# Twelve products with the C row on GpSimd instead of eight, in the scan of a Mamba block on eight cores

## The chip, the cores and the metric

The kernel runs on the 8 cores of one Trainium2 chip. Two cores share one of the four images of the batch: both run the whole first block and the whole of the following attention layer, and each writes one half of the image at the end. No data passes between cores. The time is the device time of the slowest core in microseconds (us).

## The reference, cut to what matters

The network is a chain of four residual layers. The change touches the first one, a Mamba block in four branches (the image read by rows, by columns and along both diagonals), each with 192 inner channels, 16 states and 1024 tokens:

```python
dt = softplus(dbl[..., :12] @ dtw.T + dtb)
Bm, Cm = dbl[..., 12:28], dbl[..., 28:44]
A = -exp(alog)
def step(s, inp):                       # over 1024 tokens
    xt, dtt, bt, ct = inp
    dA = exp(dtt[:, :, None] * A)
    s = s * dA + (dtt * xt)[:, :, None] * bt[:, None, :]
    return s, einsum('bds,bs->bd', s, ct)
y = ys + xh * dsk                       # then y * silu(z), and a projection
...
x = x + mamba(gn(x)); x = x + attn(gn(x)); x = x + nat(gn(x)); x = x + nat(gn(x))
```

For one channel tile and one state this is: a decay `exp(dt * A)`, a product `dt*x * B`, a first-order scan over the tokens, a product of the scan with the C row, and a sum over the 16 states.

## The kernel before, in words

Each core works through the four branches in two turns of two branches. A tile holds 64 channels of one branch in partitions 0 to 63 and the same 64 channels of the other branch in partitions 64 to 127, so there are 2 turns x 3 tiles = 6 tiles, and 6 x 16 states = 96 **steps** (`g` = 0 to 95). A step handles one state of one tile, on 128 partitions x 1024 tokens in float32:

- SyncE (SP) loads the B row of the step, spread over the partitions, into one of 3 buffers `m_brep` (L353); a load waits until GpSimd has used that buffer, three steps earlier.
- GpSimd (POOL) makes `dBx = dtx * brep` (L929) into one of 4 buffers; it waits until the scan four steps earlier is done.
- ScalarE (ACT) makes the decay `m_dA` in PSUM, in halves of 512 tokens in a ring of 3 (L722). Six steps (14, 15, 31, 32, 65, 66, the list `AHEAD`) take theirs from SBUF instead, from `m_dAx` (L736), so that ScalarE can do three whole-tile SiLUs meanwhile. GpSimd's product of the step three after the first of each pair (17, 34, 68: `HELD`) is held until the pair's scans are done.
- VectorE (DVE) scans: L1062 in one piece, L1065 and L1069 in two halves, L1058 where the decay lies in `m_dAx`. The result lies in one of 4 buffers `m_hst`.
- The scan is multiplied by the C row. As a rule TensorE (PE) spreads the C row over the partitions in PSUM (`m_crep`, two bf16 matmuls, L489) and VectorE multiplies in place (L1038), one step behind its scan. In the steps of the list `POOL_C` SP loads the C row from DRAM into one half of `m_dAx` (L347), and GpSimd multiplies (L918), behind its own `dBx` of three steps later.
- TensorE sums the product into `m_acc` with a matmul with the identity (L506); a scan waits for the sum of four steps earlier.

Each engine's order is written out by hand in loops over `g`; tables of step numbers say what else an engine does in which step: softplus pieces on GpSimd (L892, L896, L900, L903) in steps 22 to 25, 44 to 47, 54 to 57 and 72 to 75, two subtractions of the C matrix on GpSimd (L910) in steps 43 and 48, and projections and convolutions on TensorE. In a step of `POOL_C`, `replicate` returns at once, and TensorE's sum of that step, which waits for GpSimd, is issued behind the next step's other matmuls and ahead of the spreading of the step after it. A C row that GpSimd uses must not be written over while an `AHEAD` step needs `m_dAx`, so both sides wait for each other (in `load_c` and `decay_ahead`). After step 95 the kernel gates, projects, stores and gathers the four branches and goes on with the attention layers.

Of the kernel before, what the change touches and what calls it, by code (L numbers as in the profile page):

```python
# [65 lines left out]
HALVES = [(g, h) for g in range(STEPS) if g not in AHEAD for h in range(2)]  # L66
FIRST = {g: q for q, (g, h) in enumerate(HALVES) if h == 0}
SPLITS = [g for g in FIRST if FIRST[g] % DA_RING == DA_RING - 1]
POOL_C = [40, 61, 81, 84, 87, 90, 93, 94]
STORE_AT, CHI_AT, CAST64_AT, CAST96_AT, SUB_AT = 44, 40, 42, 47, {43: 0, 48: 1}  # L70


# [39 lines left out]
def mamba(nc, d, kept):  # L112
    x1, ident, gdev, eps = kept.x1, kept.ident, kept.gdev, kept.eps
    with ExitStack() as ctx:
# [167 lines left out]
        def place(g):  # L282
            i, s = divmod(g, NS)
            return i, s, i // TILES, i % TILES
# [4 lines left out]
        def dve_products(g):  # L289
            return g - len([c for c in POOL_C if c < g])  # L290

# [6 lines left out]
        def _(sp):  # L298
# [37 lines left out]
            def load_c(c):  # L336

                k = POOL_C.index(c)
                _, s, t, _ = place(c)
                used = [a for a in AHEAD if a < c]  # L340
                if used:
                    sp.wait_ge(scan_done, used[-1] + 1)
                if k >= 2:
                    sp.wait_ge(hC_pool, k - 1)
                sp.wait_ge(c_out[t], 16)
                for q in range(2):
                    sp.dma_start(dAx[LO * q:LO * q + LO, k % 2, :],  # L347
                                 d["bc"][t, BC + q * NS + s].partition_broadcast(LO)).then_inc(csb_in[k % 2], 16)

            def load_b(g):  # L350
                _, s, t, _ = place(g)
                for q in range(2):
                    sp.dma_start(brep[LO * q:LO * q + LO, g % R_RING, :],  # L353
                                 d["bc"][t, q * NS + s].partition_broadcast(LO)).then_inc(brep_in[g % R_RING], 16)
# [8 lines left out]
            for g in range(R_RING, STEPS):  # L363
# [4 lines left out]
                load_b(g)  # L368
                if g - 1 in POOL_C:
                    load_c(g - 1)  # L370
# [9 lines left out]
        def _(pe):  # L380
# [96 lines left out]
            def replicate(g):  # L477

                _, s, t, _ = place(g)
                if s == 0:  # L480
                    pe.wait_ge(ccast_done, 2 * (t + 1))
                    pe.wait_ge(pick_done, 1)
                    pe.wait_ge(gat_done, 2)
                if g in POOL_C:
                    return
# [7 lines left out]
            def total(g):  # L493

                i, s, t, j = place(g)
                if s == 0:
                    if i:
                        pe.wait_ge(gated, i)
                    else:
                        pe.wait_ge(relu_done, 2)  # L500
                if g in POOL_C:
                    pe.wait_ge(hC_pool, POOL_C.index(g) + 1)
                else:
# [1540 lines left out]
```

## Time and profile before

| what | value |
|---|---|
| time, median of 3 runs | 578.77 us (574.32 to 580.72) |
| time of the profiled execution | 580.09 us |
| its span, slowest core (5) | 578.2 us |
| VectorE busy | 429.7 us, 74% |
| TensorE busy | 501.2 us, 87% |
| GpSimd busy | 341.5 us, 59% |
| ScalarE busy | 293.9 us, 51% |
| scans, first to last | 53.4 to 397.9 us |

The span is the time from the first to the last instruction of one core; the execution's own time has 1.9 us more around it. Busy shares are means over the whole span, and the scans are its middle part: what bounds them is read from that stretch alone. The lists of instructions in order of time give, for each group, its start, its length, the engine, the line, output and inputs, the number of instructions, and in brackets how long the engine sat idle before it and what ended that.

### The profile page before, as it was taken

The page shows a single profiled execution, that of the slowest core. Times are in us where ns is not written, and L with a number is a line of the kernel's source. Part 1 is how long each engine was busy: PE and PEld are TensorE (multiplying, and loading weights), DVE is VectorE, ACT ScalarE, POOL GpSimd, SP SyncE. Part 2 cuts the span into 40 slices and gives each one's busy share as a digit, 9 for nine tenths or more (in the row PEclk, how much of TensorE's full clock was granted, in tenths as well). Part 3 has the DMA queues.
Part 4 walks back from the last instruction along what each step waited for, and adds up shares of the span by engine and source line. Part 5 has one row for each costly group of instructions (what it writes and reads, how often), then busy time and mean ns, then how long its engine had stood idle before and what let it go on. Part 6 is the DMA issues. An engine that isn't in the chain of part 4 may idle for free. (4 is left out here: it accounts for less than half of the span.)

```text
span 578.2 us, 6958 instructions; the slowest of 8 cores (568.6 to 578.2 us)
## 1 busy us (share of the span) xinstructions
PE 501.2 (87%) x2410; PEld 267.1 (46%) x2410; DVE 429.7 (74%) x425; ACT 293.9 (51%) x553; POOL 341.5 (59%) x225
## 2 busy tenths in 40 slices
PE   5896699989988966799979676988999999998996
PEld 3432233323333322266223222544867777886894
DVE  2557699999999988789999999997244437542541
ACT  1558553865474482564577443552026518752363
POOL 3157799789867889889749998994510033000400
PEclk9897699999999999689989999999999999998889
DMA  8326765776685854745856479980342000000000
GB/s 196 91 51 140 183 155 135 166 163 150 140 177 145 212 140 110 180 112 152 179 141 163 125 186 217 222 213 3 108 148 84 0 3 2 2 1 1 2 2 15
DMA packets 23571, 66.70 MB, mean 115 GB/s; under 512 B 6288, under 2 KB 8272, under 8 KB 23280
## 3 DMA queue, kind: packets, MB, share of 16 engines
q1 hardware_dynamic: 22640, 64.69, 46.0%
q0 software_dynamic: 896, 1.57, 1.4%
q8 instruction: 19, 0.31, 0.2%
q14 instruction: 16, 0.13, 0.1%
HBM read 63.56 MB, written 1.90 MB: 113 GB/s over the span
## 5 line engine op out<-in xcount | busy, mean ns | idle before, releaser
L929 POOL TENSOR_TENSOR m_dBx<-m_dtx,m_brep 128x1024 f32<-128x1024 f32 x95 | 224.2, 2377 | 45.2 <-DMA m_brep<-bc 27.2
L506 PE MATMUL m_acc<-m_hst,ident 128*128 128x512 f32 x384 | 187.8, 614 | 8.0 <-DVE m_zs L1043 3.4
L722 ACT ACTIVATE m_dA<-m_dt,m_aneg 128x512 f32<-128x512 f32 x180 | 119.0, 684 | 120.3 <-DVE m_hst L1062 90.6
L1062 DVE TENSOR_TENSOR_SCAN m_hst<-m_dA,m_dBx 128x1024 f32<-128x1024 f32 x60 | 136.8, 2280 | 10.3 <-ACT m_dA L722 8.0
L506 PEld LDWEIGHTS m_acc<-m_hst,ident 128*128 128x128 f32 x384 | 74.0, 196 | 76.6 <-issue 50.5
L1038 DVE TENSOR_TENSOR m_hst<-m_hst,m_crep 128x1024 f32<-128x1024 f32 x88 | 105.2, 1196 | 2.7 <-PE m_crep L489 2.7
L489 PE MATMUL m_crep<-m_cpart,m_pick 128*128 128x512 bf16 x176 | 54.8, 394 | 44.8 <-DVE m_hst L1038 39.8
L1616 POOL COPY t_xw<-t_xnp 97x100 f32<-97x100 f32 (+2 forms) x66 | 15.9, 294 | 101.3 <-DVE t_xnp L1742 101.3
L489 PEld LDWEIGHTS m_crep<-m_cpart,m_pick 128*128 128x128 bf16 x176 | 11.7, 98 | 106.7 <-DVE m_hst L1038 76.5
L1069 DVE TENSOR_TENSOR_SCAN m_hst<-m_dA,m_hst,m_dBx 128x512 f32<-128x512 f32 x30 | 38.5, 1283 | 1.2 <-ACT m_dA L722 0.2
L1065 DVE TENSOR_TENSOR_SCAN m_hst<-m_dA,m_dBx 128x512 f32<-128x512 f32 x30 | 36.4, 1214 | 3.8 <-POOL m_dBx L929 3.8
L1672 ACT ACTIVATE t_pr<-t_sc,t_nmx 128x100 f32<-128x100 f32 (+3 forms) x78 | 28.8, 372 | 4.5 <-DVE t_nmx L1819 4.4
L1380 PE MATMUL t_ps_t<-ident 128*128 128x128 f32 x172 | 28.6, 319 | 0.0
L883 POOL DMA_INDIRECT m_fe<-tok,m_idx x16 | 17.1, 1071 | 18.4 <-DMA tok<-m_dt 14.4
L1380 PEld LDWEIGHTS t_ps_t<-ident 128*128 128x128 f32 x172 | 24.8, 222 | 2.6 <-issue 1.7
L420 PE MATMUL m_work<-m_seq,m_wconv 97*64 97x512 f32 x96 | 25.9, 618 | 0.0
L1695 ACT COPY t_pT<-t_ps_t 100x512 f32<-100x512 f32 (+3 forms) x22 | 11.4, 520 | 23.6 <-PE t_ps_t L1540 23.6
L918 POOL TENSOR_TENSOR m_hst<-m_hst,m_dAx 128x1024 f32<-128x1024 f32 x8 | 18.8, 2355 | 1.9 <-DVE m_hst L1069 1.2
L517 PEld LDWEIGHTS m_work<-m_wout,m_zs 128*128 128x128 f32 x84 | 15.3, 200 | 9.5 <-issue 6.8
L517 PE MATMUL m_work<-m_wout,m_zs 128*128 128x192 f32 x84 | 17.4, 340 | 1.1 <-DVE m_zs L1082 0.8
L1566 PE MATMUL t_ps_s<-t_pT,t_vk 100*32 100x64 f32 (+8 forms) x300 | 14.4, 220 | 2.3 <-ACT t_pT L1695 2.3
L1058 DVE TENSOR_TENSOR_SCAN m_hst<-m_dAx,m_dBx 128x1024 f32<-128x1024 f32 x6 | 16.4, 2742 | 0.0
(275 smaller groups left out, 714.3 us busy)
## 6 DMA issues: line engine op xcount, KB each, us to landing
m_brep<-bc SPq DMA_DIRECT2D x192, 256.0 KB, 4.8
m_dAx<-bc SPq DMA_DIRECT2D x16, 256.0 KB, 5.3
t_table<-in_table SPq DMA_DIRECT2D x1, 1526.0 KB, 9.5
m_cw<-in_convw SPq DMA_DIRECT2D x2, 672.0 KB, 7.1
t_table<-in_table SPq DMA_DIRECT2D x1, 1045.5 KB, 11.7
m_cres<-m_bcs SPq DMA_DIRECT2D x6, 128.0 KB, 3.6
feat<-m_fe SPq DMA_DIRECT2D x4, 192.0 KB, 2.0
m_hst<-in_w_in SPq DMA_DIRECT2D x1, 672.0 KB, 5.4
```

What stands on the lines that cost most here:

```text
L420: mm = pe.matmul(dst[LO * i:LO * i + LO], wconv[:, i, n, LO * j:LO * j + LO], seq[:, 2 * t + i, n + HALF * h:n + HALF * (h + 1)], start=n ...
L489: mm = pe.matmul(half(crep, h), pick[:, s, :, :].rearrange("p i m -> p (i m)"), half(cpart[:, t, :], h), start=True, stop=True)
L506: mm = pe.matmul(half(acc, h), ident[:, :], half(hst[:, g % H_RING, :], h), start=s == 0, stop=s == NS - 1)
L517: mm = pe.matmul(out[:, q * 2 * C:(q + 1) * 2 * C], y[:, j, bass.ts(2 * n + q, P)], wout[:, t, j, :], start=j == tiles[0], stop=j == tiles ...
L722: nc.scalar.activation(dA_half(q), half(dt[:, i % DT_RING, :], h), ACT.Exp, scale=aneg[:, t, j, s:s + 1]).then_inc(dA_done, 1)
L929: pool.tensor_tensor(dBx[:, g % B_RING, :], dtx[:, i % DTX_RING, :], brep[:, g % R_RING, :], ALU.mult).then_inc(dBx_done, 1)
L1038: dve.tensor_tensor(h, h, crep[:, :], ALU.mult).then_inc(hC_done, 1)
L1062: dve.tensor_tensor_scan(out, dA[:, a:a + L], inp, 0.0, ALU.mult, ALU.add).then_inc(scan_done, 1)
L1065: dve.tensor_tensor_scan(half(out, 0), dA_half(FIRST[g]), half(inp, 0), 0.0, ALU.mult, ALU.add).then_inc(scan_mid, 1)
L1069: dve.tensor_tensor_scan(half(out, 1), dA_half(FIRST[g] + 1), half(inp, 1), out[:, HALF - 1:HALF], ALU.mult, ALU.add).then_inc(scan_done, 1)
L1380: pe.matmul(bank[:, 0:P], ident[:, :], ident[:, :], start=True, stop=True)
L1672: e = nc.scalar.activation(pr[0:rows, n % DEEP, i * nk:(i + 1) * nk], sc[0:rows, n % DEEP, i * nk:(i + 1) * nk], ACT.Exp, bias=nmx[0:rows, ...
```

## The change

Four steps are added to the list of steps whose product with the C row GpSimd makes. Nothing else in the file changes.

```diff
-POOL_C = [40, 61, 81, 84, 87, 90, 93, 94]
+POOL_C = [26, 37, 40, 58, 61, 78, 81, 84, 87, 90, 93, 94]
```

In each of steps 26, 37, 58 and 78 this takes one product off VectorE and two spreading matmuls off TensorE, puts one product on GpSimd's queue three steps later, puts two loads of a C row on SP's queue, and moves TensorE's sum of that step. On GpSimd's queue, the first new product stands between `dBx` of steps 29 and 30, the second between 40 and 41 (three steps ahead of L910):

```order
 L929 TENSOR_TENSOR m_dBx<-m_dtx,m_brep 128x1024
 L903 TENSOR_TENSOR m_dtx<-m_dt,m_xh 128x1024
-L929 TENSOR_TENSOR m_dBx<-m_dtx,m_brep 128x1024 x18
+L929 TENSOR_TENSOR m_dBx<-m_dtx,m_brep 128x1024 x4
+L918 TENSOR_TENSOR m_hst<-m_hst,m_dAx 128x1024
+L929 TENSOR_TENSOR m_dBx<-m_dtx,m_brep 128x1024 x11
+L918 TENSOR_TENSOR m_hst<-m_hst,m_dAx 128x1024
+L929 TENSOR_TENSOR m_dBx<-m_dtx,m_brep 128x1024 x3
 L910 TENSOR_TENSOR m_cres<-m_cres,m_cpart 128x1024
 L918 TENSOR_TENSOR m_hst<-m_hst,m_dAx 128x1024
```

Eighteen products `dBx` in a row are now broken by two products with the C row. On GpSimd's queue near the end of the scans, the fourth new product stands between `dBx` of steps 81 and 82:

```order
 L929 TENSOR_TENSOR m_dBx<-m_dtx,m_brep 128x1024
 L903 TENSOR_TENSOR m_dtx<-m_dt,m_xh 128x1024
-L929 TENSOR_TENSOR m_dBx<-m_dtx,m_brep 128x1024 x9
+L929 TENSOR_TENSOR m_dBx<-m_dtx,m_brep 128x1024 x6
+L918 TENSOR_TENSOR m_hst<-m_hst,m_dAx 128x1024
+L929 TENSOR_TENSOR m_dBx<-m_dtx,m_brep 128x1024 x3
 L918 TENSOR_TENSOR m_hst<-m_hst,m_dAx 128x1024
 L929 TENSOR_TENSOR m_dBx<-m_dtx,m_brep 128x1024 x3
```

From there to the end GpSimd has such a product after every third `dBx`. On TensorE's queue at steps 25 to 28 (L506 sums, L420 is the convolution of the second turn, L489 the spreading):

```order
 L506 MATMUL m_acc<-m_hst,ident 128x512 x2
 L420 MATMUL m_work<-m_seq,m_wconv 64x512 x2
-L489 MATMUL m_crep<-m_cpart,m_pick 128x512 x2
-L506 MATMUL m_acc<-m_hst,ident 128x512 x2
-L420 MATMUL m_work<-m_seq,m_wconv 64x512 x2
-L489 MATMUL m_crep<-m_cpart,m_pick 128x512 x2
-L506 MATMUL m_acc<-m_hst,ident 128x512 x2
-L420 MATMUL m_work<-m_seq,m_wconv 64x512 x2
+L506 MATMUL m_acc<-m_hst,ident 128x512 x2
+L420 MATMUL m_work<-m_seq,m_wconv 64x512 x2
+L489 MATMUL m_crep<-m_cpart,m_pick 128x512 x2
+L420 MATMUL m_work<-m_seq,m_wconv 64x512 x2
```

The spreading of step 26 is gone, and the sum of step 26 has moved behind the convolution of step 27.

## Rows read from the trace of the kernel before

**Rows 1.** Busy time by engine in two stretches, with TensorE's granted clock, core 5.
```profile
core 5: us, PE busy (x) PEld busy (x) DVE busy (x) ACT busy (x) POOL busy (x), PEclk, DMA share, GB/s
93.00:208.00 115.00, 106.03 (x298) 36.23 (x296) 112.11 (x77) 67.98 (x93) 94.13 (x40) 1.00 0.73 167
235.00:250.00 15.00, 12.88 (x23) 5.84 (x24) 12.24 (x9) 10.00 (x15) 11.32 (x6) 0.54 0.84 186
```

**Rows 2.** VectorE's waits from 93 to 400 us: total, times, longest, core 5.
```profile
DVE m_hst L1062 <- ACT m_dA L722: 6.8, 3, 3.8
```

**Rows 3.** Span and granted clock by core.
```profile
core 0: 575.0 us, clock 0.954
core 2: 578.1 us, clock 0.965
core 5: 578.2 us, clock 0.955
```

**Rows 4.** VectorE in order of time, around step 61, core 5.
```profile
284.96 1.19 DVE L1038 TENSOR_TENSOR m_hst<-m_hst,m_crep 128x1024 f32<-128x1024 f32 x1
286.08 1.22 DVE L1065 TENSOR_TENSOR_SCAN m_hst<-m_dA,m_dBx 128x512 f32<-128x512 f32 x1
...
288.53 2.26 DVE L1062 TENSOR_TENSOR_SCAN m_hst<-m_dA,m_dBx 128x1024 f32<-128x1024 f32 x1
```

**Rows 5.** GpSimd in order of time, products of steps 61 to 67, core 5.
```profile
282.27 4.68 POOL L929 TENSOR_TENSOR m_dBx<-m_dtx,m_brep 128x1024 f32<-128x1024 f32 x2 [3.90 <-DMA m_brep<-bc]
286.90 2.36 POOL L918 TENSOR_TENSOR m_hst<-m_hst,m_dAx 128x1024 f32<-128x1024 f32 x1
289.21 4.70 POOL L929 TENSOR_TENSOR m_dBx<-m_dtx,m_brep 128x1024 f32<-128x1024 f32 x2
294.47 2.35 POOL L929 TENSOR_TENSOR m_dBx<-m_dtx,m_brep 128x1024 f32<-128x1024 f32 x1 [0.57 <-DMA m_brep<-bc]
```

**Rows 6.** Loads of B rows (page) and the two issues of a C row (SP).
```profile
m_brep<-bc SPq DMA_DIRECT2D x192, 256.0 KB, 4.8
...
271.39 1.15 SPq L347 DMA_DIRECT2D m_dAx<-bc  x2
```

**Rows 7.** GpSimd in order of time, products of steps 29 to 33, core 5.
```profile
155.22 2.35 POOL L929 TENSOR_TENSOR m_dBx<-m_dtx,m_brep 128x1024 f32<-128x1024 f32 x1 [0.82 <-DMA m_brep<-bc]
159.00 4.67 POOL L929 TENSOR_TENSOR m_dBx<-m_dtx,m_brep 128x1024 f32<-128x1024 f32 x2 [1.43 <-DMA m_brep<-bc]
164.73 4.68 POOL L929 TENSOR_TENSOR m_dBx<-m_dtx,m_brep 128x1024 f32<-128x1024 f32 x2 [1.05 <-DVE m_hst L1062]
```

**Rows 8.** VectorE in order of time, scans of steps 31 and 32, core 5.
```profile
169.06 2.50 DVE L1058 TENSOR_TENSOR_SCAN m_hst<-m_dAx,m_dBx 128x1024 f32<-128x1024 f32 x1
171.49 1.19 DVE L1038 TENSOR_TENSOR m_hst<-m_hst,m_crep 128x1024 f32<-128x1024 f32 x1
172.60 2.28 DVE L1058 TENSOR_TENSOR_SCAN m_hst<-m_dAx,m_dBx 128x1024 f32<-128x1024 f32 x1
```

**Rows 9.** GpSimd in order of time, steps 42 to 48, core 5.
```profile
197.72 4.66 POOL L929 TENSOR_TENSOR m_dBx<-m_dtx,m_brep 128x1024 f32<-128x1024 f32 x2 [2.22 <-DMA m_brep<-bc]
204.21 2.14 POOL L910 TENSOR_TENSOR m_cres<-m_cres,m_cpart 128x1024 f32<-128x1024 f32 x1 [1.83 <-ACT m_cpart L694]
...
229.52 2.13 POOL L910 TENSOR_TENSOR m_cres<-m_cres,m_cpart 128x1024 f32<-128x1024 f32 x1
```

**Rows 10.** ScalarE in order of time, ahead of the decay of step 48, core 5.
```profile
231.69 1.04 ACT L700 CAST m_cpart<-m_cres 32x1024 bf16<-32x1024 f32 x1 [5.28 <-POOL m_cres L910]
```

**Rows 11.** VectorE, scans of steps 65 and 66, core 5.
```profile
295.13 3.84 DVE L1058 TENSOR_TENSOR_SCAN m_hst<-m_dAx,m_dBx 128x1024 f32<-128x1024 f32 x1
...
301.15 2.27 DVE L1058 TENSOR_TENSOR_SCAN m_hst<-m_dAx,m_dBx 128x1024 f32<-128x1024 f32 x1
```

**Rows 12.** Core 0: VectorE's scan of step 65, GpSimd's products of steps 65 to 67.
```profile
290.93 3.08 DVE L1058 TENSOR_TENSOR_SCAN m_hst<-m_dAx,m_dBx 128x1024 f32<-128x1024 f32 x1
...
287.16 9.00 POOL L929 TENSOR_TENSOR m_dBx<-m_dtx,m_brep 128x1024 f32<-128x1024 f32 x3
```

**Rows 13.** Core 2: the same scan and products.
```profile
294.60 4.39 DVE L1058 TENSOR_TENSOR_SCAN m_hst<-m_dAx,m_dBx 128x1024 f32<-128x1024 f32 x1
...
289.80 7.04 POOL L929 TENSOR_TENSOR m_dBx<-m_dtx,m_brep 128x1024 f32<-128x1024 f32 x3
```

**Rows 14.** Core 2: GpSimd at steps 83 and 93, VectorE's last product.
```profile
353.80 4.66 POOL L929 TENSOR_TENSOR m_dBx<-m_dtx,m_brep 128x1024 f32<-128x1024 f32 x2 [2.15 <-DMA m_brep<-bc]
...
397.29 4.65 POOL L918 TENSOR_TENSOR m_hst<-m_hst,m_dAx 128x1024 f32<-128x1024 f32 x2
...
403.34 1.22 DVE L1038 TENSOR_TENSOR m_hst<-m_hst,m_crep 128x1024 f32<-128x1024 f32 x1 [3.09 <-PE m_crep L489]
```

**Rows 15.** Core 5: GpSimd's last product.
```profile
395.83 2.34 POOL L918 TENSOR_TENSOR m_hst<-m_hst,m_dAx 128x1024 f32<-128x1024 f32 x1 [1.21 <-DVE m_hst L1069]
```

## The prediction, as it was put on record

> **What bounds the kernel now.** I read the page's busy shares first, then the busy time by stretch, because the shares average over unlike parts. In the stretch from 93 to 208 us, which is steps 10 to 41, VectorE is busy 112.11 of 115.00 us and GpSimd 94.13 [rows 1]. VectorE sets the pace there, and GpSimd is the engine with the least room after it. The list of VectorE's waits shows where something else takes over: three waits for the decay from ScalarE, 6.8 us together, the longest 3.8 [rows 2]. That longest one is step 48. The spans by core come last: cores 2 and 5 are level at 578.1 and 578.2 us, core 0 has 575.0 [rows 3], so an effect has to reach both of the slow ones to count.
>
> **The price of one move.** On VectorE a product starts at 284.96 and the next scan at 286.08; at step 61, whose product is already on GpSimd, scan follows scan, 286.08 to 288.53 [rows 4]. A product out of the queue therefore frees 286.08 - 284.96 = 1.12 us. Four of them make 4.5 us, if nothing takes them back. On GpSimd each adds 2.36 us [rows 5], 9.4 us in all, which cost nothing only as long as GpSimd was idle or ahead there. TensorE loses two matmuls a step; I cost that at nothing, since it only gives TensorE room. SP issues two more loads, 1.15 us [rows 6], behind a B load and ahead of the next one, which waits for a `dBx` at least 2.35 us later; that queue hides it. The C row's traffic can delay the B loads behind it: the only such case ahead of step 48 is the C row of step 40, and there GpSimd waits 2.22 us for its B row [rows 9]. So I bound it by 0 and 2.2 us of GpSimd's time, wherever GpSimd has no lead.
>
> **Step 26.** GpSimd ends `dBx` of step 29 at 157.57 and idles 1.43 us [rows 7]. The new product takes 157.6 to 159.9, so `dBx` of step 30 comes 0.9 us late and ends at 162.3. That end lets SP issue the B load of step 33: half a pair of issues and 4.8 us [rows 6] put its arrival at 162.3 + 0.6 + 4.8 = 167.7. VectorE, 1.12 us ahead, wants to start the scan of step 31 at 169.06 - 1.12 = 167.9 [rows 8]. That scan reads both inputs from SBUF, and such scans and GpSimd's products exclude each other: it took 2.50 us against 2.28 for the next, and its surplus ends where `dBx` of step 33 does, at 164.73 + 4.68 = 169.41 [rows 7, 8]; step 65 shows the same with 3.84 us [rows 11]. Now both come within 0.3 us of each other. If the scan goes first, `dBx` 33 runs from 170.2 to 172.5, and the scan of step 32, due at 172.60 - 1.12 - 0.22 = 171.3, waits 1.2 us. If GpSimd goes first, scan 31 waits until 170.05, 2.1 us. Against 1.12 + 0.22 (the old overlap) that leaves +0.1 or -0.8 us; if neither meets, +1.3. I take 0, next to the first.
>
> **Step 37.** VectorE gains 1.12, but step 48 waits for ScalarE, ScalarE waits 5.28 us for GpSimd's L910 [rows 10], and GpSimd runs without a gap from the L910 of step 43 at 204.21 to that one at 229.52 [rows 9]. So only an earlier start at 204.21 counts. GpSimd's idle time ahead of it is 2.22 + 1.83 = 4.05 us; the new product takes 2.36, which leaves 1.7 for the gain and for later B loads. The ends are +1.1 (loads unmoved) and 1.7 - 2.2 = -0.5 (loads as late as behind step 40's row). I take 0.3 on core 5 and 0 on core 2, near the middle.
>
> **Step 58.** The new product falls into the 3.90 us that GpSimd waits for step 63's load [rows 5], so from there GpSimd stays where it was, and VectorE comes 1.12 earlier to step 65. On core 5 that scan started at 295.13, behind `dBx` 67 (294.47 to 296.82), and ended at 298.97 [rows 5, 11]. Now it starts at 294.0, ahead of it, and ends at 296.3: 2.7 us earlier. `dBx` 67 then ends at 298.65, 0.2 after scan 66 is due: net 2.5. On core 2 products 65 to 67 ran back to back, 289.80 to 296.84, and the scan sat behind the last [rows 13]; 1.12 earlier it waits for `dBx` 66 only, to 294.5, and slips in ahead of 67, as core 0 shows (three products in 9.00 us, the scan inside them [rows 12]). It ends at 296.7, not 298.99: 2.3. On core 0 the scan already slips in, at the end of `dBx` 66, and gains nothing. Ends: 0 and 2.7.
>
> **Step 78.** GpSimd's wait for step 83's load, 2.15 us on core 2 [rows 14], covers the product but for 0.2. From there core 2 is GpSimd's: its last two products run back to back to 401.94, and VectorE's last product waits 3.09 us behind them [rows 14]; VectorE's gain is worth 0 there. On core 5 GpSimd's last product waited 1.21 us for VectorE [rows 15], so about half arrives: 0.5. Ends: -2.2 (not covered) and +1.1.
>
> **Sum.** Core 5: 0 + 0.3 + 2.5 + 0.5 = 3.3, span 574.9. Core 2: 0 + 0 + 2.3 + 0 = 2.3, span 575.8. Core 0: 0 + 0.3 + 0 + 1.1 = 1.4, span 573.6. The slowest goes from 578.2 to 575.8, 2.4 us. The profiled execution took 580.09, 1.3 above the median of the runs, so **578.77 - 2.4 = 576.4 us**. The ends sum to -0.8 - 0.5 + 0 - 2.2 = -3.5 and 1.3 + 1.1 + 2.7 + 1.1 = 6.2, so 582.3 and 572.6.
>
> **Rivals.**
> - *Step 65 gains nothing.* If GpSimd comes later by what the C row of step 58 delays, the slow cores look like core 0. Then 0.1 is left: 578.7. For it: core 0. Against it: the 3.90 us of cover.
> - *All four gains arrive.* Steps 31 and 32 miss the collision and step 37's gain reaches step 48: 572.6. Against it: 167.7 against 167.9.
> - *GpSimd becomes the bound* from step 81, where it has a product more after every third `dBx`. Its price is 2.36 us less what the load of step 83 still covers. It decides as soon as that load no longer waits, for instance because the new C row has delayed every load alike. On core 2 the end hangs on GpSimd, so 2.2 come on top, and with -0.8 and -0.5 from steps 26 and 37 and the lock of step 65 kept: 578.8 + 3.5 = 582.3, slower than before.
> - *TensorE's clock.* TensorE waits for GpSimd's product in steps 27, 59 and 79. The stretch after its long wait ahead of step 48 has a granted clock of 0.54, which is mostly the lower of its two levels, and VectorE is busy 12.24 of 15.00 us there [rows 1]: 2.8 us lost. One such stretch more on a slow core gives 579.2. Against it: around steps 26 and 58 TensorE has convolutions and projections to do.
> - *Every moved product holds VectorE up.* If GpSimd's product blocked VectorE for its length, a move would cost 2.36 - 1.12 = 1.24, four of them 5.0: 583.8. Against it: beside the product of step 61 (286.90 to 289.26) the scans of 62 and 63 ran at 2.45 and 2.26 us [rows 4, 5], as their decay lies in PSUM. The Trainium skill ("Perfetto Trace Analysis", section "Optimizing Scalar/DVE Operations") warns that the two engines share an SBUF read port, so that moving work between them might not help. By it the time would be this rival's; the trace bears it out at the six `AHEAD` scans only.
>
> **How the numbers follow.** Forecast 0.45, step 65 without gain 0.22, all four 0.14, GpSimd bound 0.10, clock 0.07, every product blocking 0.02. 1% is 5.8 us, about what a measurement of this kernel can tell from no change: the three runs lie 6.4 us apart. Faster by over 1% means under 573.0, which only part of the all-four case with a favourable run reaches: 0.14. Slower by over 1% means over 584.6, which takes the blocking rival or GpSimd's together with the clock: 0.04. The rest, 0.82, is no change. The range reaches from just below the all-four case to most of GpSimd's: 572.0 to 581.0.
>
> **What would show it.** Right: 84 products on VectorE and 12 on GpSimd; scan 65 at about 2.3 to 3.3 us on cores 2 and 5, not 3.8 to 4.4; a longer scan 31 or 32; the L910 of step 43 hardly earlier than 204; GpSimd back to back in the last fifteen steps of core 2. Wrong: scans 31 and 32 both at 2.28 us; scan 65 as before; a new wait of VectorE for `dBx` (L929) anywhere behind step 26, or for the spread row (L489) at steps 28, 60 or 80; a new stretch of lower clock behind step 78.

## The result and the profile after

The change made the kernel slower. The median of 22 runs was 581.84 us (577.18 to 590.72), that of the kernel before beside it 576.40; the ratio is **1.0079, with a 95% interval of 1.0051 to 1.0106**, about 4.5 us; it leaves out disturbed executions, which the medians hold. The forecast was 576.4 us, 572.0 to 581.0. The profiled execution took 579.25 us; its spans are 564.3 to 577.4 us, core 4 the slowest ([rows 3] for before).

The page after, three of its costliest groups and the two kinds of loads. The columns behind the bar are busy time, mean ns, and the engine's idle time just before them with what ended most of it; in the last two lines they are KB of one load and the median time from its issue to its landing, in us:

```profile
L506 PE MATMUL m_acc<-m_hst,ident 128*128 128x512 f32 x384 | 191.2, 623 | 19.5 <-POOL m_hst L918 14.9
...
L1038 DVE TENSOR_TENSOR m_hst<-m_hst,m_crep 128x1024 f32<-128x1024 f32 x84 | 100.5, 1196 | 5.7 <-PE m_crep L489 5.7
...
L918 POOL TENSOR_TENSOR m_hst<-m_hst,m_dAx 128x1024 f32<-128x1024 f32 x12 | 28.2, 2353 | 0.5 <-DVE m_hst L1069 0.5
...
m_brep<-bc SPq DMA_DIRECT2D x192, 256.0 KB, 4.7
m_dAx<-bc SPq DMA_DIRECT2D x24, 256.0 KB, 5.4
```

The moves were made: 84 products on VectorE, 12 on GpSimd. Two waits have grown: TensorE sat idle for 19.5 us ahead of its sums (8.0 on the page of before), 14.9 of them for GpSimd's products, and VectorE's products waited 5.7 us for the spread row (2.7 on the page of before). The latter is one of the signs named as "wrong".

Where the time went is read from the starts of VectorE's scans in the trace, from the scan of one step to that of another, as a mean over the eight cores:

| scans | before | after | difference |
|---|---|---|---|
| 26 to 30 | 13.5 | 12.4 | -1.1, on every core |
| 30 to 33 | 10.3 | 10.7 | +0.4 |
| 37 to 44 | 25.5 | 25.8 | +0.3 |
| 57 to 61 | 13.5 | 12.6 | -0.9, on every core |
| 64 to 67 | 12.6 | 12.5 | -0.1 |
| 77 to 81 | 13.5 | 12.9 | -0.6 |
| 81 to 84 | 10.2 | 13.4 | **+3.2** (10.2 on core 0, 12.1 to 15.3 on the others) |

The large row is step 78's. Core 1, VectorE in order of time; a bracket holds the idle time before the instruction and what ended it:

```profile
347.00 1.20 DVE L1038 TENSOR_TENSOR m_hst<-m_hst,m_crep 128x1024 f32<-128x1024 f32 x1
348.11 2.28 DVE L1062 TENSOR_TENSOR_SCAN m_hst<-m_dA,m_dBx 128x1024 f32<-128x1024 f32 x1
354.12 1.22 DVE L1038 TENSOR_TENSOR m_hst<-m_hst,m_crep 128x1024 f32<-128x1024 f32 x1 [3.73 <-PE m_crep L489]
356.05 1.23 DVE L1043 TENSOR_TENSOR m_zs<-m_acc,m_zs 128x1024 f32<-128x1024 f32 x1 [0.71 <-PE m_acc L506]
357.19 1.21 DVE L1065 TENSOR_TENSOR_SCAN m_hst<-m_dA,m_dBx 128x512 f32<-128x512 f32 x1
```

The product of step 80 waits 3.73 us for its spread row, the gate of the channel tile (L1043, the tile's sums times `silu(z)`) 0.71 more for the sums. On core 1 of the kernel before neither waits:

```profile
351.21 1.19 DVE L1038 TENSOR_TENSOR m_hst<-m_hst,m_crep 128x1024 f32<-128x1024 f32 x1
352.32 1.21 DVE L1043 TENSOR_TENSOR m_zs<-m_acc,m_zs 128x1024 f32<-128x1024 f32 x1
```

TensorE and then GpSimd in the change, core 1, same time:

```profile
344.33 0.59 PE L489 MATMUL m_crep<-m_cpart,m_pick 128*128 128x512 bf16 x2
349.38 3.78 PE L506 MATMUL m_acc<-m_hst,ident 128*128 128x512 f32 x4 [4.46 <-POOL m_hst L918]
352.95 1.06 PE L489 MATMUL m_crep<-m_cpart,m_pick 128*128 128x512 bf16 x2
```

```profile
337.82 2.35 POOL L929 TENSOR_TENSOR m_dBx<-m_dtx,m_brep 128x1024 f32<-128x1024 f32 x1 [1.10 <-DMA m_brep<-bc]
342.37 4.65 POOL L929 TENSOR_TENSOR m_dBx<-m_dtx,m_brep 128x1024 f32<-128x1024 f32 x2 [2.20 <-issue]
346.98 2.35 POOL L918 TENSOR_TENSOR m_hst<-m_hst,m_dAx 128x1024 f32<-128x1024 f32 x1
```

TensorE works in order. It spreads the row of step 79 at 344.33, waits 4.46 us for step 78's product, and only then sums it (two matmuls of the kernel, four records in the trace) and spreads the row of step 80. The product, at 346.98, stands behind the `dBx` of steps 80 and 81, and these had to wait for their B rows: the bracket on core 1 names no releaser, but on the five cores whose landings the trace has, `dBx` of step 80 begins 0.12 us after its B row has landed. Step 78 is the last but one of the 16 states of its tile, so two steps later VectorE's gate needs all the tile's sums: nothing is left to take up the delay.

On core 4, the slowest, VectorE waits for GpSimd itself as well, another sign named as "wrong". The B row of step 80 took 10.8 us there, and its scan comes late:

```profile
346.00 2.29 DVE L1062 TENSOR_TENSOR_SCAN m_hst<-m_dA,m_dBx 128x1024 f32<-128x1024 f32 x1 [2.99 <-POOL m_dBx L929]
```

And the sums are slow on core 1: step 78's took 3.78 us, spreading 1.06; nine microseconds earlier spreading took 0.59. That is the lower of TensorE's two levels. Busy time from 345 to 360 us on cores 0, 1 and 2 of the change (length; busy us of PE, PEld, DVE, ACT and POOL, with instructions; granted clock; DMA share; GB/s):

```profile
345.00:360.00 15.00, 12.61 (x36) 5.75 (x35) 14.93 (x11) 6.39 (x10) 13.25 (x7) 1.00 0.89 211
...
345.00:360.00 15.00, 9.30 (x19) 4.01 (x20) 10.53 (x8) 4.17 (x7) 15.00 (x7) 0.77 0.92 209
...
345.00:360.00 15.00, 12.33 (x33) 5.61 (x33) 13.29 (x10) 5.29 (x9) 13.53 (x7) 0.91 0.85 197
```

and on core 3 of the kernel before:

```profile
345.00:360.00 15.00, 10.41 (x23) 3.85 (x24) 14.93 (x12) 5.75 (x9) 10.87 (x6) 0.89 0.94 211
```

With the change VectorE's busy time falls with the granted clock (14.93 us at 1.00, 13.29 at 0.91, 10.53 at 0.77). On core 1 the product is also later. On cores 0 and 2 it ends nearly equally late, 5.9 and 6.0 us behind scan 78, and scan 81 to scan 84 takes 10.2 and 12.1 us: that difference goes with the clock. Before, a core at 0.89 kept 14.93: there the lower clock fell into a stretch in which VectorE did not wait for TensorE.

So the theories were: the loss is step 78's (A), by its C row's traffic (A1) or by GpSimd's additional 2.36 us (A2); it is that of the other three steps (B); what arrives is lost again behind the scans (C); step 78's product stands in GpSimd's order behind late rows, and TensorE behind the product (D); it is TensorE's clock (E).

### The profile page after: what moved, and what is told of

It reads as the page before. It is cut to its first block and busy times, and to the rows that moved or that the text cites. A ratio compares the mean times of both kernels' runs of the same rounds, so it can differ in the third digit from the quotient of the medians.

```text
span 577.4 us, 6940 instructions; the slowest of 8 cores (564.3 to 577.4 us)
## 1 busy us (share of the span) xinstructions
PE 494.9 (86%) x2387; PEld 263.8 (46%) x2402; DVE 428.2 (74%) x421; ACT 294.2 (51%) x553; POOL 351.1 (61%) x229
## 5 line engine op out<-in xcount | busy, mean ns | idle before, releaser
L506 PE MATMUL m_acc<-m_hst,ident 128*128 128x512 f32 x384 | 191.2, 623 | 19.5 <-POOL m_hst L918 14.9
L1062 DVE TENSOR_TENSOR_SCAN m_hst<-m_dA,m_dBx 128x1024 f32<-128x1024 f32 x60 | 136.8, 2280 | 11.4 <-ACT m_dA L722 8.1
L506 PEld LDWEIGHTS m_acc<-m_hst,ident 128*128 128x128 f32 x384 | 74.4, 198 | 94.1 <-issue 54.8
L1038 DVE TENSOR_TENSOR m_hst<-m_hst,m_crep 128x1024 f32<-128x1024 f32 x84 | 100.5, 1196 | 5.7 <-PE m_crep L489 5.7
L489 PE MATMUL m_crep<-m_cpart,m_pick 128*128 128x512 bf16 x153 | 49.1, 396 | 37.3 <-DVE m_hst L1038 29.9
L1616 POOL COPY t_xw<-t_xnp 97x100 f32<-97x100 f32 (+2 forms) x66 | 15.9, 302 | 98.8 <-DVE t_xnp L1742 98.8
L489 PEld LDWEIGHTS m_crep<-m_cpart,m_pick 128*128 128x128 bf16 x168 | 11.8, 99 | 92.6 <-DVE m_hst L1038 53.8
L918 POOL TENSOR_TENSOR m_hst<-m_hst,m_dAx 128x1024 f32<-128x1024 f32 x12 | 28.2, 2353 | 0.5 <-DVE m_hst L1069 0.5
L883 POOL DMA_INDIRECT m_fe<-tok,m_idx x16 | 15.8, 989 | 17.7 <-DMA tok<-m_dt 13.1
L420 PE MATMUL m_work<-m_seq,m_wconv 97*64 97x512 f32 x96 | 25.9, 618 | 0.6 <-ACT m_seq L782 0.6
L1380 PE MATMUL t_ps_t<-ident 128*128 128x128 f32 x172 | 26.2, 300 | 0.0
L1695 ACT COPY t_pT<-t_ps_t 100x512 f32<-100x512 f32 (+3 forms) x22 | 11.4, 520 | 23.6 <-PE t_ps_t L1540 23.6
L1380 PEld LDWEIGHTS t_ps_t<-ident 128*128 128x128 f32 x172 | 22.5, 204 | 2.0 <-issue 1.0
L517 PEld LDWEIGHTS m_work<-m_wout,m_zs 128*128 128x128 f32 x84 | 14.4, 190 | 8.9 <-issue 6.2
## 6 DMA issues: line engine op xcount, KB each, us to landing
t_table<-in_table SPq DMA_DIRECT2D x1, 1045.5 KB, 12.1
```

What stands on the lines that cost most here:

```text
L489: mm = pe.matmul(half(crep, h), pick[:, s, :, :].rearrange("p i m -> p (i m)"), half(cpart[:, t, :], h), start=True, stop=True)
L506: mm = pe.matmul(half(acc, h), ident[:, :], half(hst[:, g % H_RING, :], h), start=s == 0, stop=s == NS - 1)
L517: mm = pe.matmul(out[:, q * 2 * C:(q + 1) * 2 * C], y[:, j, bass.ts(2 * n + q, P)], wout[:, t, j, :], start=j == tiles[0], stop=j == tiles ...
L918: pool.tensor_tensor(h, h, dAx[:, k % 2, :], ALU.mult).then_inc(hC_pool, 1)
L1038: dve.tensor_tensor(h, h, crep[:, :], ALU.mult).then_inc(hC_done, 1)
L1062: dve.tensor_tensor_scan(out, dA[:, a:a + L], inp, 0.0, ALU.mult, ALU.add).then_inc(scan_done, 1)
```

## The experiments

All kernels were timed like the change. "Low" counts the cores on which a stretch of lower clock begins in step 80 or 81. Where a kernel has lines added, its line numbers are one to eleven higher than those of the change.

| kernel | ratio, 95% interval | scans 77-81 | 81-84 | low |
|---|---|---|---|---|
| the change | 1.0079, 1.0051-1.0106 | 12.9 | 13.4 | 7 |
| again (before, unchanged) | 1.0022, 0.9977-1.0067 | 13.5 | 10.2 | 0 |
| only78 | 1.0081, 1.0051-1.0111 | 12.4 | 13.2 | 8 |
| only37 | 1.0044, 1.0003-1.0084 | 13.5 | 10.2 | 0 |
| no78 | 1.0047, 1.0010-1.0083 | 13.5 | 10.2 | 0 |
| row78 | 1.0045, 1.0011-1.0078 | 13.5 | 10.2 | 0 |
| work78 | 1.0018, 0.9984-1.0052 | 12.4 | 11.4 | 3 |
| early78 | 1.0060, 1.0023-1.0096 | 12.4 | 10.5 | 1 |
| order78 | 1.0038, 0.9995-1.0082 | 14.2 | 10.9 | 6 |
| no37_early78 | 1.0045, 1.0005-1.0085 | 12.4 | 10.5 | 1 |
| early37_78 | 1.0026, 0.9992-1.0059 | 12.4 | 11.0 | 3 |
| early78_81 | 1.0005, 0.9967-1.0043 | 12.4 | 11.2 | 3 |
| warm78 | 1.0047, 1.0010-1.0085 | 12.4 | 12.7 | 0 |
| warm78_six | 1.0054, 1.0014-1.0095 | 13.0 | 12.0 | 2 |
| warm_both | 1.0022, 0.9993-1.0052 | 12.4 | 11.0 | 0 |
| warm_both_six | 1.0008, 0.9965-1.0050 | 12.4 | 10.8 | 0 |

**How fine the timing is.**

> The kernel before itself, unchanged, timed as the others are. Both theories: ratio 1.000, mean span over the cores within 0.5 us of the kernel before. If it comes out some 1.5 us slower, as the run with an unused C row did, then that much of every other ratio is the way of measuring.

The unchanged kernel came out 0.2% above itself, with an interval of nearly half a per cent to either side, and row78 below, in which VectorE loses nothing from scan 77 to scan 84, at 1.0045. Differences of under some 2 us between totals are not settled here; the stretches of the trace carry the argument. The mean of the eight cores' spans depends less on a single core. Over the same runs it is 573.2 us in the change, and 569.6 to 570.3 in the kernel before as timed beside the experiments; against before it is 0.6 us longer in again and in no78, 3.1 in only78, 1.4 in early78 and 0.2 shorter in early78_81, with standard errors of some 0.5. So some 3 of the 4.5 us are common to the cores, and the rest is a wider spread among them.

**Which step.** Edits of one line, `POOL_C`, shown against the change (for only37, 37 in place of 78 in the list of only78):

```
-POOL_C = [26, 37, 40, 58, 61, 78, 81, 84, 87, 90, 93, 94]
+POOL_C = [40, 61, 78, 81, 84, 87, 90, 93, 94]               only78
+POOL_C = [26, 37, 40, 58, 61, 81, 84, 87, 90, 93, 94]       no78
```

> The kernel before with the product of step 78 alone moved to GpSimd. Theory A (the loss is step 78's): about 3 us slower than before, ratio near 1.005; from the scan of step 81 to that of step 84 some 13 us as a mean over the cores, 10.2 before; the B rows of steps 80 and 81 land about 10 us after their issue, 5 to 6 before. Theory B (the loss comes from steps 26, 37 and 58, by the exclusion at scans 31, 32 and 65 and by ScalarE's decays): 0 to 1 us faster than before, and 10 to 11 us from scan 81 to scan 84.

> The change without step 78 (26, 37 and 58 stay moved). Theory A: about 1 us faster than before, ratio 0.997 to 0.999, scan 81 to scan 84 back at 10.2 us. Theory B: still 3 to 5 us slower than before, ratio 1.005 or more.

Step 78 alone gives the whole loss (1.0081), and scan 81 to scan 84 is lengthened in no kernel without it. But without it the change is not faster, which theory A expected; the intervals of 1.0047 and 1.0079 overlap. By the mean of the spans no78 is where the unchanged kernel is. Its trace shows where the gain of the other moves goes. Of 1.1 and 0.9 us at steps 26 and 58, 0.6 is lost from scan 30 to scan 33 and 0.5 from 37 to 44, and scan 84 to scan 87 takes 10.9 us, not 9.5. On three cores of that last stretch (12.3 to 12.7) the product of step 81 ends 7.6 to 7.9 us behind its scan, and TensorE has a lower clock behind the wait for it.

> The kernel before with the product of step 37 alone moved. Theory A (step 37 costs like step 78, by a C row three steps ahead of the next one's): the B row of step 39 lands 8 us or more after its issue, 5 before; GpSimd waits 3 us or more for it; scan 37 to scan 44 does not fall below the 25.4 us of before, and the time is 0 to 2 us longer. Theory B (the wait of step 48 hides whatever step 37 gains or loses): scan 37 to scan 52 stays at its 59.5 us and the ratio is 1.000.

Theory A's side again, in the scans: the B row of step 39 took 7.3 to 8.7 us (5.1 to 6.2 unchanged), scan 37 to scan 44 took 25.9 us, not less than 25.4. VectorE's waits from step 38 to step 42 on core 5 (us in total, times, longest), first of only37, then unchanged:

```profile
DVE m_hst L1062 <- ACT m_dA L722: 3.8, 2, 3.2
DVE m_hst L1038 <- PE m_crep L489: 0.5, 1, 0.5
```

```profile
DVE m_hst L1062 <- ACT m_dA L722: 2.7, 1, 2.7
```

The 1.12 us that the move frees go into 1.1 us more of waiting for ScalarE's decays and 0.5 for the spread row. Its mean span is 2.4 us above before, and 0.5 us of scan 37 to scan 44 do not account for that.

**Row or work.** Three kernels take step 78's move apart: the row early, the row without the product, the product without the row.

```
+C_AT = {78: 76}                                             early78
-                if g - 1 in POOL_C:
-                    load_c(g - 1)
+                for c in POOL_C:
+                    if g == C_AT.get(c, c + 1):
+                        load_c(c)
...
+                if g - 1 == 78:                             row78, in the kernel before
+                    load_unused(g - 1)
...
-                if g - 1 in POOL_C:                         work78, in only78
+                if g - 1 in POOL_C and g - 1 not in UNLOADED:
```

> The change, with step 78's C row requested behind the B row of step 76 and not behind that of step 79; the products stay where they are. Theory A1 (step 78 costs time by its C row's traffic): the B rows of 80 and 81 land in 5 to 7 us again, scan 81 to scan 84 takes 10 to 11 us, and the time is 1 to 2 us below before, ratio 0.997. Theory A2 (it costs time by GpSimd's 2.36 us more work): scan 81 to scan 84 stays at 12.5 us or more and the ratio at 1.005 or more.

> The kernel before, with step 78's C row loaded behind the B row of step 79 as in the change and then not used: VectorE keeps the product, GpSimd gets no work. A1: the B rows of 80 and 81 land in about 10 us, scan 77 to scan 84 takes 25 to 27 us as a mean (23.7 before), ratio 1.003 to 1.005. A2: scan 77 to scan 84 stays within 0.5 us of 23.7, ratio 1.000.

> The kernel before with step 78's product moved but its C row not loaded: the product multiplies by what that buffer still holds, so the output leaves that row out. Theory D (row and product cost time only together): as with the early row, scan 77 to scan 84 takes 22.6 to 23 us, against 25.6 with the row requested at its place and 23.7 before; ratio 0.997 to 1.002. Theory A2 (GpSimd's 2.36 us alone): 25 us or more and a ratio like that with the row, 1.008.

Median time from issue to landing of the B rows of steps 80 to 82 (halves of 256 KB), core 4, in four kernels: before, the change, row78, early78:

```profile
m_brep<-bc SPq DMA_DIRECT2D x6, 256.0 KB, 4.0
```

```profile
m_brep<-bc SPq DMA_DIRECT2D x6, 256.0 KB, 9.0
```

```profile
m_brep<-bc SPq DMA_DIRECT2D x6, 256.0 KB, 6.6
```

```profile
m_brep<-bc SPq DMA_DIRECT2D x6, 256.0 KB, 4.6
```

The row delays the rows behind it, and asked for earlier it hardly does: with early78 six cores have 10.2 us and keep the 1.1 of scan 77 to 81, which is A1's forecast. The time is not: 1.0060, where A1 expected 0.997. Core 1 there, the same instructions as above, without a wait:

```profile
348.51 2.28 DVE L1064 TENSOR_TENSOR_SCAN m_hst<-m_dA,m_dBx 128x1024 f32<-128x1024 f32 x1
350.71 1.19 DVE L1040 TENSOR_TENSOR m_hst<-m_hst,m_crep 128x1024 f32<-128x1024 f32 x1
351.82 1.21 DVE L1045 TENSOR_TENSOR m_zs<-m_acc,m_zs 128x1024 f32<-128x1024 f32 x1
```

But row78 held no scan up (23.7 us from 77 to 84, as before; its ratio of 1.0045, which A1 expected, comes from elsewhere), so A1 by itself falls: GpSimd's lead swallows late rows as long as no product stands behind them. On core 4 of the change that lead was used up, and there the late row held scan 80 up by 2.99 us. Nor does the work alone explain it: work78 takes 23.7 us as a mean, where A2 expected 25 or more and D 22.6 to 23. It loses nothing from scan 81 to scan 84 on five cores, and on three 2.6 to 4.2 us, though its rows are nearly on time (4.4 to 6.7 us for step 80's, 4.7 to 6.4 in the two profiles without the move). These are the three with a lower clock; they are also the three with the latest products, 6.8 to 7.0 us behind scan 78 (5.7 at most on the others). TensorE on the worst of them, core 2:

```profile
344.90 0.59 PE L490 MATMUL m_crep<-m_cpart,m_pick 128*128 128x512 bf16 x2
348.93 3.78 PE L507 MATMUL m_acc<-m_hst,ident 128*128 128x512 f32 x4 [3.44 <-POOL m_hst L919]
352.93 0.63 PE L490 MATMUL m_crep<-m_cpart,m_pick 128*128 128x512 bf16 x1 [0.22 <-issue]
```

Again a wait for the product, then its sum in 3.78 us.

**GpSimd's order.** In order78 the product follows `dBx` of step 79 at once:

```
+LAG_C = {78: 1}
-                if g - 3 in POOL_C:
-                    times_c(g - 3)
+                for c in POOL_C:
+                    if g == c + LAG_C.get(c, 3):
+                        times_c(c)
```

> The change with step 78's product put right behind dBx of step 79 in GpSimd's order, ahead of those of 80 and 81; the C rows are requested where the change requests them. Theory D (the late rows cost time by way of the order: the product stands behind two dBx that wait for rows, and TensorE and the spread row of step 80 stand behind the product): VectorE's wait of 3 to 4 us for the spread row goes, scan 80 comes about 1 us late behind a later dBx instead, and scan 77 to scan 84 takes about 24 us, against 26.3 with the change and 23.7 before. Theory A1 in its plain form (late rows hold up the scans by themselves): it stays at 26.

Scan 77 to scan 84 took 25.1 us, between the two forecasts: the spread row's wait shrank, but the product now delays the `dBx` behind it (14.2 us in the first stretch), and six cores had a lower clock still.

**TensorE's clock.** Idle matmuls fill the wait, ahead of the sum of step 78:

```
+WARM_C = {78: 12}                                           warm78; {78: 6} in warm78_six
                 beside(g)
+                if g - 1 in WARM_C:
+                    if g > max(PRE_AT):
+                        pe.wait_ge(pre_done, KT // 2)
+                    else:
+                        pe.wait_ge(relu_done, 2 * (TILE_COUNT - 1))
+                    keep_warm(WARM_C[g - 1], work[:, :])
                 if g - 1 in POOL_C:
                     total(g - 1)
```

> The change with twelve idle matmuls (256 columns each, into a bank of PSUM that nothing uses there) on TensorE ahead of its wait for step 78's product; the rows and the products stay as in the change. Theory E (most of the loss is TensorE's: while it waits for the product its granted clock falls to the lower level, and the sums and the spread row behind it take twice as long): no stretch of lower clock begins in steps 80 and 81, and scan 81 to scan 84 falls from 13.4 to between 10.5 and 11.8 us as a mean over the cores; what stays is the late product itself. Theory D alone (the late product, whatever the clock): it stays at 13 us or more. In both the B rows of 80 and 81 still land late.

> The change with six idle matmuls, not twelve, ahead of TensorE's wait for step 78's product. With twelve every core lost 2.6 us from scan 81 to scan 84, and on six cores of seven looked at they ran 2 us and more past the end of the product. Theory E: half of them end before the product does, so that loss goes: 10.2 to 10.6 us on cores whose product ends within 4.5 us of scan 78, 11 to 12.5 on the others, 10.5 to 11.8 as a mean, with no stretch of lower clock in steps 80 and 81 or one on a single core. Theory D: 12.5 us or more as a mean, on cores with and without a stretch of lower clock.

Twelve were too many: no core had a lower clock, but the idle matmuls themselves ended last, and the stretch took 12.4 to 12.8 us on every core. Six (twelve records) leave TensorE waiting 2.08 us on core 1 of warm78_six, at full clock, and then:

```profile
344.04 2.75 PE L385 MATMUL m_work<-ident 128*128 128x256 f32 x12
348.88 1.98 PE L507 MATMUL m_acc<-m_hst,ident 128*128 128x512 f32 x4 [2.08 <-POOL m_hst L925]
350.70 0.59 PE L490 MATMUL m_crep<-m_cpart,m_pick 128*128 128x512 bf16 x2
```

```profile
351.40 1.22 DVE L1045 TENSOR_TENSOR m_hst<-m_hst,m_crep 128x1024 f32<-128x1024 f32 x1 [1.56 <-PE m_crep L490]
353.05 1.23 DVE L1050 TENSOR_TENSOR m_zs<-m_acc,m_zs 128x1024 f32<-128x1024 f32 x1 [0.42 <-PE m_acc L507]
```

The sum in 1.98 us, spreading in 0.59, and VectorE waits 1.56, not 3.73. The mean of 12.0 lies between the two forecasts, because both are right in part. It shows when each core's time is set against how late its product ended behind the end of its own scan of step 78:

| product ends behind scan 78 | scans 81-84 at full clock | with a lower clock |
|---|---|---|
| up to 5.9 us | 10.2 (the change's core 0, five cores of work78) | 11.8, 11.9 (a core each of early37_78 and no37_early78) |
| 6.4 to 6.5 | 10.7, 10.8 (warm78_six) | 12.2 to 12.5 (only78, four cores) |
| 7.1 to 7.4 | 11.4 (warm78_six) | 13.5 (the change), 14.4 (only78) |
| 7.7 to 8.2 | 12.1, 12.4 (warm78_six) | 14.8 (the change), 15.0 (only78) |

At full clock every microsecond past 5.9 costs about one; the lower clock adds some 1.5 to 3. In the change the products of the eight cores end 5.9 to 11.1 us behind scan 78. On the cores at 7.4 and 8.0 us lateness alone would cost 1.5 and 2.1, and 3.3 and 4.6 were lost: each cause has about half.

**What is left of the gain.** Without step 37, which never paid, with early rows and with TensorE kept busy:

```
+POOL_C = [26, 40, 58, 61, 78, 81, 84, 87, 90, 93, 94]
+C_AT = {78: 76}                     no37_early78;  {37: 36, 78: 76} in early37_78, with 37
+C_AT = {78: 76, 81: 78}             early78_81, warm_both, warm_both_six
+WARM_C = {78: 8, 90: 8}             warm_both;  {78: 6, 90: 6} in warm_both_six
```

> The change without step 37 and with step 78's C row requested behind the B row of step 76. Theory A (the loss is made by the rows of 37 and 78, and what is left gains 1.1 us at each of steps 26, 58 and 78, less 0.4 at the scans of 31 and 32): 2 to 3 us faster than before, ratio 0.995 to 0.997. Theory C (a step's gain in the scans is lost again in the attention part or at TensorE's lower clock): ratio 1.000 to 1.006, though each of the stretches 26 to 30, 57 to 61 and 77 to 81 is 1 us shorter.

> The change with both C rows early: step 37's behind the B row of step 36, step 78's behind that of step 76. Theory A: the B row of step 39 lands in about 5 us, scan 37 to scan 44 falls from 25.8 us by about 1.1, and the time is 0 to 1 us below the change without step 37. Theory B: scan 37 to scan 52 is as without step 37, and so is the time.

> The change without step 37, with the C rows of 78 and 81 requested behind the B rows of steps 76 and 78. Theory D: the B row of step 83, which took 6 to 10 us with only 78's row early, lands in 5 to 7, the wait for the spread row at step 83 goes, and scan 84 to scan 87 takes 9.5 to 9.7 us, not 10.6; the time is 1 us shorter than with 78's row alone early. Theory C (what arrives in the scans is lost in what follows them): the scans gain this and the time does not.

> The change without step 37, with the C rows of 78 and 81 early, and with eight idle matmuls on TensorE ahead of its waits for the products of 78 and of 90. Theory E: scan 81 to scan 84 takes 10.2 us on all cores (11.2 as a mean without the idle matmuls, 12.3 to 12.9 on the three cores with a stretch of lower clock), scan 90 to scan 95 falls below 16 us (17.0 without), and the time is 1 to 3 us below the kernel before, ratio 0.995 to 0.999. Theory D alone: both stretches as without the idle matmuls, ratio 1.000.

> The change without step 37, the C rows of 78 and 81 early, six idle matmuls, not eight, ahead of TensorE's waits for the products of 78 and 90. Theory E: scan 81 to scan 84 takes 10.2 us, scan 90 to scan 95 14.8 (11.0 and 15.2 with eight); the scans as a whole are 2 to 3 us shorter than those of the kernel before, and the time 1 to 2 us, ratio 0.997 to 1.000, near what these runs can tell from nothing. Against it: the unchanged kernel, timed in this way, came out at 1.0022, so up to 1.002 would still be that gain.

In no37_early78 each of the three stretches is 1.1 us shorter on every core, and the time is not, as theory C has it. Part of what was given back shows. Scan 30 to 33 is 0.6 longer (10.9). Scan 84 to 87 takes 10.6 us for 9.5, by two cores (12.7 and 13.2) on which the product of step 81 ends 8.5 and 9.0 us behind its scan and TensorE then has a lower clock. The B row of step 83, which follows 81's C row, took 7.7 to 9.9 us (6.2 to 8.7 before), and with 81's row early as well the stretch is 9.8. early37_78 missed: asked for behind step 36's row, step 37's C row delays the B rows of 37 to 39 instead (5.8 to 9.4 us for the last), and scan 37 to 44 stays at 25.9. From scan 81 to scan 84 every core of warm_both has 11.0, those of warm_both_six 10.2 to 11.5, and scan 90 to 95 takes 15.2 and 15.9 us (17.0 in early78_81, 15.5 before). The best version, early78_81, stands at 1.0005 (0.9967 to 1.0043), which is no gain that these runs can tell. From scan 12 to the last scan's end the three profiles of before, row78 and the unchanged kernel show 295.5, 293.5 and 294.0 us, warm_both 292.4 and warm_both_six 293.2: 1 to 2 us of the 3.3 are left in the scans. early78 has 292.2 and still the ratio 1.0060. Behind the scans, where theory C puts the loss, the profiles show none beyond their own spread: from the last scan's end to the end of the span all seventeen profiles take 175.9 to 177.7 us as a mean over the cores, and the two of the unchanged kernel 177.5 and 175.9. Where the rest goes, and why the totals don't show even that, stays open.

## Why the prediction was wrong, point by point

- **The price of a move** held: 1.1 us at step 26, 0.9 at 58, and 1.1 at 78 in only78, wherever nothing waits.
- **Step 26** was taken at 0, as its gain against a collision at scans 31 and 32. The collision came, but cost less: the stretches give -1.1 and +0.4. Core 5 of the change, VectorE and GpSimd:

```profile
164.74 3.93 DVE L1058 TENSOR_TENSOR_SCAN m_hst<-m_dAx,m_dBx 128x1024 f32<-128x1024 f32 x1
168.60 1.19 DVE L1038 TENSOR_TENSOR m_hst<-m_hst,m_crep 128x1024 f32<-128x1024 f32 x1
169.71 2.28 DVE L1058 TENSOR_TENSOR_SCAN m_hst<-m_dAx,m_dBx 128x1024 f32<-128x1024 f32 x1
```

```profile
164.17 2.35 POOL L929 TENSOR_TENSOR m_dBx<-m_dtx,m_brep 128x1024 f32<-128x1024 f32 x1 [1.07 <-DMA m_brep<-bc]
172.13 6.98 POOL L929 TENSOR_TENSOR m_dBx<-m_dtx,m_brep 128x1024 f32<-128x1024 f32 x3 [5.60 <-DVE m_hst L1058]
```

  Scan 31 and `dBx` of step 33 met, and the scan took 3.93 us, 2.50 in [rows 8]. The Trainium skill's warning of a shared port ("Perfetto Trace Analysis", section "Optimizing Scalar/DVE Operations") is again borne out at such scans only.
- **Step 37** was sized as a gain of 0.3 and 0; it cost 0.3 to 0.5 from scan 37 to scan 44. It was argued from GpSimd alone. ScalarE's decays in steps 39 to 42 were not looked at.
- **Step 58** missed: 2.3 to 2.5 us were put on scan 65. The 0.9 arrived, but scans 64 to 67 took 12.5 us as a mean, 12.6 before. On cores 2 and 5, which the forecast followed, scan 65 fell from 4.39 and 3.84 us to 3.07 and 2.91, within the sign named as "right"; on cores 0, 1 and 7 it rose from 3.1 to between 4.1 and 4.5. The unchanged kernel's second profile has 2.95 on core 5, so which cores collide changes from one execution to the next. The collision moved between cores and did not go; for the mean the rival "step 65 gains nothing" came true.
- **Step 78** is the term that failed. Its ends were -2.2 and +1.1; over scans 77 to 84 the change lost 2.6 us as a mean, and 6.0 on core 4, the slowest. Its argument, that GpSimd's wait for step 83's load "covers the product but for 0.2", priced GpSimd's time. It should have priced the product's deadline: TensorE's order puts the spread row of step 80, and the gate two steps on, behind it, and 5.9 us behind scan 78 is the latest that cost nothing at full clock.
- **The DMA bound** of 0 to 2.2 us was too small: behind step 78's C row the B row of step 80 took 10.8 us on core 4 and 7.0 to 8.6 on cores 5 to 7, against 4.8 to 5.1, and GpSimd sat idle ahead of that step's `dBx` for 5.7 us on core 4 and 3.8 on core 5; on the other six it was 2.1 to 2.3, about the bound. The bound came from step 40's row, the only near case; at 78 the row meets B rows that are asked for one after the other.
- **TensorE's cost "at nothing"** overlooked that its in-order wait is also idleness, and idleness was followed by the lower clock. The rivals "TensorE's clock" (0.07) and "GpSimd becomes the bound" (0.10, by a C row that has delayed the loads) each named a part of what happened, and together they stand only in the 0.04 for over 1% slower. GpSimd did not become the bound from step 81 on: scan 84 to scan 87 takes 9.5 us, as before. That this rival's time, 582.3, lies so near the measured 581.84 is luck.
- **Spread over cores.** The forecast followed cores 0, 2 and 5 of one execution. The spread among the cores of one execution is 4.1 us after (standard deviation; 3.2 to 3.8 before), and the slowest of eight moves more than their mean. That the lower clock, which strikes some cores and not others, makes this spread is likely and not shown.

Shown: step 78, its late product behind late rows, the share of the lower clock, all from scan 77 to scan 84. Not shown: what part of the 4.5 us lies outside these scans, and why early78, which loses nothing there on six cores, came out at 1.0060. The unchanged kernel's own 1.0022 is a hint that up to 1 or 2 us are the way of timing.

## What to carry to other kernels

A moved operation has a deadline, not just a duration: ask which engine waits for it in order, what is queued behind that wait, and how near a place lies where all of it is needed. Before a transfer is added, look at how closely the transfers behind it follow each other; the same row asked for three steps earlier cost nothing on six cores of eight. An idle TensorE is paid twice if its clock falls and what it does next is on the path.

## What the runs showed of the hardware

- In the change TensorE waited 2.5 to 7.6 us for step 78's product on seven cores, and its granted clock fell to the lower level on these seven; on the eighth, core 0, it waited 2.36 us and kept the full clock. On core 1 the sum behind the wait took 3.78 us, not 1.98. With idle matmuls ahead of that wait the clock fell on none of eight cores (twelve of them) or on two (six).
- The same lower clock a step later cost at most 0.2 us in the kernel before (scan 81 to scan 87 took 19.7 us on core 4 and 19.9 on core 3, 19.7 at full clock).
- One 512 KB C row among B rows that follow each other at 2.3 us: on core 4 the halves of the next three took 6.6 us (row78) and 9.0 (the change) as a median, not 4.0, and VectorE's scans showed nothing of it as long as GpSimd had a lead (row78).
